# Nine shared tiles ahead of the routed ones instead of eight, and the first expert's weight pieces asked for later in the row loop

**Trace summary.** One profiled execution on the slowest core, in us unless ns is written; L12 is line 12 of the kernel. 1 busy time (PEld: TensorE's weight loads), 2 busy tenths in 40 slices (PEclk: granted clock), 3 DMA queues, 4 the chain that ended last, 5 costly groups with the idle time before them and its releaser, 6 DMA issues.

```text
span 899.1 us, 14999 instructions
## 1 busy us (share of the span) xinstructions
PE 876.6 (98%) x4622; PEld 771.9 (86%) x4623; DVE 365.3 (41%) x772; ACT 265.3 (30%) x585; POOL 372.1 (41%) x463
## 2 busy tenths in 40 slices
PE   6999989999999799999999999999999999999997
PEld 5888879897888688888888888888888888888886
DVE  5444687884674232122222122222122222124664
ACT  4454423334333212222222222222222222222221
POOL 2011022231055376866709576580851930004550
PEclk9999999999999899999999999999999999999999
DMA  8971414344268645544515445361441611114671
GB/s 331 393 295 59 137 47 148 135 141 149 86 223 299 234 126 152 135 141 123 153 47 156 132 124 151 100 175 47 138 139 47 171 47 47 47 47 117 197 244 62
DMA packets 67530, 129.06 MB, mean 144 GB/s; under 512 B 7996, under 2 KB 10172, under 8 KB 67496
## 3 DMA queue, kind: packets, MB, share of 16 engines
q1 hardware_dynamic: 45576, 82.68, 29.2%
q10 hardware_dynamic: 16800, 29.17, 10.0%
q0 software_dynamic: 5120, 16.78, 5.7%
HBM read 87.18 MB, written 41.42 MB: 143 GB/s over the span
## 4 chain that ended last, share of the span: by engine, by line
PE 91%; DVE 4%; DMA 1%; POOL 1%; issue 1%; ACT 1%; ACTq 0%; SPq 0%; DVEq 0%
PE bank L140 44%; PE bank L1003 21%; PE bank L465 5%; PE bank L993 4%; PE bank L555 3%; PE bank L488 3%; PE bank L474 2%; PE bank L973 2%; PE bank L451 2%; PE bank L1005 1%; PE bank L458 1%; PE bank L578 1%; PE bank L443 1%; POOL slot_rows L832 1%; DVE stats L600 1%
## 5 line engine op out<-in xcount | busy, mean ns | idle before, releaser
L140 PE MATMUL bank<-w,xT_hi 128*128 (+2 forms) x1320 | 299.6, 369 | 0.0
L140 PEld LDWEIGHTS bank<-w,xT_hi 128*128 128x128 f32 x1320 | 248.8, 188 | 23.7
L1081 DVE TENSOR_TENSOR hid<-hid,bank 128x228 f32<-128x228 f32 x165 | 64.6, 392 | 398.6 <-ACT hid L931 398.5
L823 POOL TENSOR_TENSOR w<-places,w 128x512 fp32r<-128x512 f32 (+2 forms) x136 | 174.7, 1288 | 0.7
L1003 PE MATMUL bank<-w,hT_hi 128*128 (+1 forms) x550 | 173.0, 395 | 0.0
L140 PE MATMUL bank<-w,xT_lo 128*128 (+2 forms) x660 | 168.4, 377 | 0.9 <-DVE xT_lo L1090 0.9
L931 ACT ACTIVATE hid<-bank 128x228 f32<-128x228 f32 x165 | 59.6, 361 | 340.7 <-PE bank L140 174.0
L813 POOL CAST w<-places 128x512 fp32r<-128x512 f32 (+1 forms) x128 | 77.7, 616 | 156.8 <-POOLq L849 142.8
L140 PEld LDWEIGHTS bank<-w,xT_lo 128*128 128x128 f32 x660 | 120.1, 189 | 14.0 <-DVE xT_lo L1090 1.0
L1003 PEld LDWEIGHTS bank<-w,hT_hi 128*128 128x128 f32 x550 | 104.1, 189 | 22.0
L1003 PE MATMUL bank<-w,hT_lo 128*128 (+1 forms) x275 | 112.1, 408 | 2.2 <-DVE hT_hi L1085 2.2
(11 more groups left out here) (141 smaller groups left out, 951.1 us busy)
## 6 DMA issues: line engine op xcount, KB each, us to landing
places<-in_w_up SPq DMA_DIRECT2D x100, 256.0 KB
places<-in_w_down SPq DMA_DIRECT2D x50, 256.0 KB
slot_rows<-zeros SPq DMA_DIRECT2D x13, 768.0 KB, 10.8
xg<-slot_rows ACTq DMA_DIRECT2D x39, 256.0 KB, 2.7
routed_rows<-out_sb ACTq DMA_DIRECT2D x39, 256.0 KB, 2.1
x_landing<-in_x SPq DMA_DIRECT2D x16, 256.0 KB, 8.9
places<-in_ctxT SPq DMA_DIRECT2D x4, 1024.0 KB, 12.5
places<-in_x SPq DMA_DIRECT2D x16, 256.0 KB, 2.9
```

The lines of the kernel that those rows point to most:

```text
L140: mm = nc.tensor.matmul(keep["banks"][c][:, 0:n], xT[a][:, k, :], moving, start=(g == 0 and k == 0), stop=(g == 2 and k == KD - 1))
L823: nc.gpsimd.tensor_tensor(part(keep, 1, version % 2, piece - 1), raw(keep, n), part(keep, 0, version % 2, piece - 1).bitcast(F32), ALU.sub ...
L1081: nc.vector.tensor_tensor(u, u, up_bank[c][:, n:2 * n], ALU.mult).then_inc(h_done, 1)
```

**Starting point.**

| what | before |
|---|---|
| median time | 898.67 us |
| the profiled execution's own time / its span | 900.91 us / 899.1 us |
| TensorE (PE) busy | 876.6 us, 98% of the span |
| VectorE, ScalarE, GpSimd busy | 365.3, 265.3, 372.1 us |
| DMA | 129.06 MB, mean 144 GB/s |
| granted TensorE clock, mean | 0.996 of full speed |
| chain that ended last, share on PE | 91% |
| longest wait of PE after 180 us | 4.2 us at L973, for the first rows read from the slots |

**Reference program.**

```python
x = x + tanh(g_xattn) * attention_block(layernorm(x), ctx)      # gated cross attention, 2048 rows of 512
x = x + tanh(g_ffn) * ffn(layernorm(x))                          # the part that the change touches

def ffn(x):                                  # E = 8 experts, K = 2, hidden size H = 682
    shared = silu(x @ sw1.T) * (x @ sw3.T) @ sw2.T               # every row
    top_p, top_i = top_k(softmax(x @ wr.T), 2)                   # two experts for each row
    gates = one_hot(top_i) * (top_p / sum(top_p))
    eo = silu(x @ ew1[e].T) * (x @ ew3[e].T) @ ew2[e].T          # for each expert e
    return shared + sum over e of gates[e] * eo[e]
```

**Patch.**

`FIRST` goes from 8 to 9, so LAST goes from 8 to 7. That moves one shared step from behind the routed ones to ahead of them; `TURNS` stays on steps 2 to 7. It also changes a number of row tiles per closing step: `n = -(-TILES // (LAST - 2))` goes from 3 to 4 (in `added_in`). In the queue of SyncE the pieces 8 to 10, 11 to 13 and 14 to 16 of version 1 stood behind row tiles 5, 8 and 11; now they stand behind tiles 7, 12 and 15.

```diff
-FIRST = 8
+FIRST = 9
 LAST = TILES - FIRST
 ROUTED = (2 * N - E) // P + E
 STEPS = FIRST + ROUTED + LAST
...
             load(1, piece)
         for i in range(4, TILES):
             load_tile(i)
-            if i % 3 == 2:
-                for piece in range(i + 3, min(i + 6, NP)):
+            if i in (7, 12, 15):
+                for piece in range(*{7: (8, 11), 12: (11, 14), 15: (14, NP)}[i]):
                     load(1, piece)
```

**After the run.** The edit saved 0.64% of the run time.

| what | before | after |
|---|---|---|
| median of six runs | 899.16 us (898.65 to 900.13) | 893.55 us (892.45 to 893.85) |
| ratio | | 0.9936, 95% interval 0.9925 to 0.9946 |
| the profiled execution's own time / span | 900.91 / 899.1 us | 893.59 / 891.8 us |
| PE busy in 300 to 320 us | 15.28 us | 20.00 us |

What follows compares the result with a forecast made beforehand. TensorE was taken to bound the kernel, without a gap except one hole before the first routed tile. 898.67 us less that 7.04 us hole gave 891.6; the forecast was 891.8 us, range 890.6 to 894.2.

Steps and rivals of the forecast that it cites:

- The request for the first routed rows comes one step later: At ScalarE's wait for the scatters: request moves 11.80 us later, reached at about 307.2 us instead of about 295.4.
- The new order of the load queue lets rows go ahead of weight pieces: In the load queue: scatters, which landed at 307.6 us in the old order, should be through well before 307.2.
- The sum, the median before less the hole: Whole kernel: 898.67 us less the 7.04 us hole before the first routed tile gives 891.6 us.
- Weight pieces that are asked for later stay hidden in ScalarE's idle time: In ScalarE's splits: pieces 8, 11 and 14 come a few us later; about 3.14 us of idle time hides this.
- The strongest way to the other side: Late pieces make ScalarE hold up TensorE: one hole gives 898.7 us, two 905.7; chance of slower 0.03.
- VectorE's additions for four tiles in a closing step: At the kernel's end: two more additions of about 0.75 us bring VectorE from 8.5 to some 10 in 11.8 us.
- The wait and the slowed clock counted together: Before the first routed tile: two steps take 31.10 us, less 11.80 and 12.26, so both together cost 7.04 us.

**Why the prediction was right in direction and mechanism, and 1.8 us too low.**

**The main cause of the measured gain.** PE (TensorE) is busy for 98% of the span, and before it stopped in one place that the change closes: ahead of its turning of the first routed tile's rows. ScalarE asked for these rows only when GpSimd's scatters of all rows to their slots had landed, and had stood 12.75 us for that. In the profiled execution the two steps there took 7.04 us more than two undisturbed ones (4.72 us of stop, 2.3 us of work at a lower clock); after the change they take 11.80 and 12.24 us, nothing more. The spans differ by 7.3 us. That the late wait is the cause was shown from three sides: with the wait alone put one step later, and eight tiles still leading, the kernel took 892.97 us; with nine leading and the old queue order 893.73 us; with seven leading, so that the wait comes earlier, 911.03 us, with 12.7 us of hole at this place and 4.1 us more at another, where PE waited for weight pieces.

**The request for the first routed rows comes one step later.** Right. ScalarE was forecast to reach it at about 307.2 us, after the last scatter; it issued the load at 307.90 with no wait for scatters, and PE turned the rows at 317.89.

**The new order of the load queue lets rows go ahead of weight pieces, so that the scatters end earlier.** Right but not needed. Each half of the change takes nearly the whole gain by itself, and the two don't add up: the order alone took 893.64 us, nine tiles alone 893.73, both together 893.55, too near to each other to be told apart. Alone, the order let the scatters land 4.1 and 2.8 us earlier than in the two profiles of the kernel before, which left PE a stop of 1.04 us and a hole of 1.33 us in place of 7.04 and 6.38. Nine leading tiles alone left no hole there.

**The sum, the median before less the hole: 898.67 - 7.04 = 891.6 us.** This is the step that missed. The 7.04 us were read in an execution of 900.91 us and subtracted from the median of three others, 2.24 us lower. From its own time the sum is 900.91 - 7.04 = 893.87 us, and the median measured is 893.55. A second profile of the same kernel confirms it: 900.22 us, hole 6.38 us, remainder 893.84. So do the profile with the order alone, 895.41 - 1.33 = 894.08, and that with seven leading tiles, 910.95 less its two holes, 894.2. The range of 890.6 to 894.2 held the time, though near its upper end. Further runs of the kernel before, 26 beside the experiments, went from 898.01 to 901.42 us, so the median of three was also a low draw; nine leading tiles alone gained 6.2 us over the 13 of them that ran beside it (899.93 to 893.73). Whether the shorter executions of the kernel before have a smaller hole or are quicker elsewhere stays open: the two that were traced took 900.91 and 900.22 us.

**Weight pieces that are asked for later stay hidden in ScalarE's idle time.** Right: it waited 1.91 and 0.96 us for them where about 3.1 us were free. The strongest way to the other side that was named, a stop of PE for these pieces, did not come.

**VectorE's additions for four tiles in a closing step, in place of three, still fit.** Right in its outcome, by a measure that doesn't bear it, and so in part by luck. Busy time was forecast at some 10 us in a step of 11.8; what decides is when the additions end, since the low parts for the next down product stand behind them. In the last group VectorE waits 1.13 us for gathered rows, and its low parts were ready just 0.4 us before PE began to load them. With ten leading tiles, the next value, the last group runs into the last product: 900.25 us, all of the gain given back, by 4.5 us of longer stop and 2.7 us of slower product. As ten leading tiles show, the greater risk lay there, and not with the pieces.

**The wait and the slowed clock counted together.** Right. In the second profile of the kernel before, PE stops for 2.89 and 0.56 us, and the granted clock is 0.50 of full speed from 310 to 315 us, 1.2 in place of 2.4 GHz, and 0.98 in the 5 us of full work after them; with the order alone it stops 1.04 us and the clock stays at 1.00. The Trainium skill, TensorE: Matmul & The Clock Gate, section Part 1: The HAM clock gate, says that "the default state is throttled, and activity releases the throttle"; these traces agree, with 0.50 behind the stop and 0.98 once PE had worked again. So stops of 3.45 and 4.72 us cost 6.38 and 7.04, and taking most of it away gave more than the time of the stop.

**What to carry to other kernels.**

Subtract a hole from the time of the execution in which it was read, and not from a median of others, above all where the executions spread by more than half of the gain (here 3.4 us beside 5.6). Where a serial prologue (here the scatters) has to end before a stage, moving independent work in front of it can hide it, as it did here; but that work was the cover of another stretch (here the gathers and additions at the end), so look at when the work there ends, and not at its busy time. Two ways of closing the same hole did not add: one of them at a time tells whether the other is worth its risk.

**What the runs showed of the hardware that had not been expected.**

A wait that goes away lets other traffic start. With nine tiles leading and the old order, ScalarE isn't held up any more, so the next weight pieces are asked for from 299.6 us on and not from 309.6, and the DMA share in 300 to 305 us is 0.94, against 0.60 and 0.58 in the two profiles of the kernel before. The last scatter, issued at 303.87 us, was then in at about 309.6, after 5.7 us; before, the one issued at 304.86 took 2.74 us. The Trainium skill, Trainium Kernel Development and Optimization, section Key Constraints, says that DMAs issued from different queues run on the same 16 engines and interleave; the two shares and landings agree with that. Here it was harmless, since the rows weren't needed until 318 us.

A long stop of PE near the end is dear as well: with ten tiles leading, the last down product's 15 large multiplications took 6.46 us after a stop of 6.17 us, against 3.76 us after the usual stop of 1.65.
